# Two column pieces of the last layer share one accumulator bank for 18 of 24 blocks

## The chip, the cores and the metric

The kernel runs on all 8 NeuronCores of one Trainium2 chip, each with a TensorE (PE, matrix multiply), a VectorE (DVE), a ScalarE (ACT), a GpSimd (POOL) and a SyncE (SP, which issues DMAs). Each core computes 256 of the 2048 rows with the same weights; the cores exchange nothing. The metric is device time in microseconds of the slowest core.

## What is computed

```python
deep = silu(x @ deep1_w + deep1_b)
deep = silu(deep @ deep2_w + deep2_b)
linear = x @ linear_w + linear_b
cross = (x * (x @ cross_w.T) + cross_b) @ proj_w + proj_b
combined = concatenate([linear, deep, cross], axis=-1)          # 2048 x 3072
combined = (combined - bn_mean) * rsqrt(bn_var + 1e-3) * bn_gamma + bn_beta
out = silu(combined @ out_w + out_b)                            # 2048 x 1024
out = (out - mean(out)) * rsqrt(var(out) + 1e-6) * ln_gamma + ln_beta
```

Rows 2048, all widths 1024, everything in float32.

## The kernel before

Float32 products are made of three passes: each operand is split into a high part and a low rest, and hi x hi, hi x lo and lo x hi are summed. ScalarE writes the high part (L395 for a weight chunk), VectorE the rest (L496). Weights come as a stream of chunks of 128 x 1024 that SP loads into a ring of six, `w_raw`, and that are split into a second ring of six, `w_split`.

Five layers (deep1, cross, deep2, proj, linear) come first, 8 tiles each; a tile takes one of the 8 PSUM banks of 512 columns in turn, so the last layer's tiles 32 to 39 stand in banks 0 to 7. ScalarE and VectorE read each bank back (`lows` in L421, then L519, which raises `norm_ready`), and the rest is written in L547.

The last layer (out_w) works the other way round: the activations are the stationary operand, out_w the moving one, and the result has rows in partitions. It has 24 blocks `q` of 128 inputs, and the core's 256 rows are two halves `r` of 128. Its 2 x 1024 sums are cut into pieces, each with a bank of its own, `Z_PIECES` (row half, first column, end, bank). For each block and row half `z_step` issues three matmuls for each piece: hi x w_hi (L353) and hi x w_lo (L354) piece by piece, then lo x w_hi (L356) for all the pieces.

The order is written out by hand. In blocks 0 to 17 (the main part) every block goes through row half 0 and row half 1, and raises `chunk_done` at its end. The last `TAIL` = 6 blocks (the tail) are done piece by piece: piece 0's six blocks, then piece 1's, and so on, each raising `z_done` at its end, so that one piece is finished by the other engines while the next is summed.

For a finished piece VectorE adds the bias in PSUM (`add_out_bias`, L566), ScalarE takes silu into `y` (L475), and VectorE takes statistics (L573). Once a row half is complete, VectorE combines them (L578) and centres (L580), GpSimd takes the root (L649, L650), and VectorE finishes (L589) what SP stores. VectorE's queue stands in the order of the code: all splits, pieces 0 and 1, centre of half 0, its first finish, piece 2 and so on.

Of the kernel before, what the change touches and what calls it, by code (L numbers as in the profile page):

```python
# [18 lines left out]
R = ROWS // CORES  # L19
RT = R // P  # L20
K = D // P
N = 512
BANKS = 8
# [4 lines left out]
TILES = len(LAYERS) * K  # L28
CHUNKS = TILES + 3 * K
TAIL = 6  # L30
# [11 lines left out]
ALU = mybir.AluOpType  # L42
# [6 lines left out]

Z_PIECES = ((0, 0, 512, 0), (0, 512, 1024, 1), (1, 0, 512, 2), (1, 512, 768, 3), (1, 768, 1024, 4))


STORES = ((0, 0, 512), (0, 512, 1024), (1, 0, 256), (1, 256, 640), (1, 640, 1024))
# [11 lines left out]
def lead_steps(piece):  # L67

    c, lo, hi = piece
    for at in range(lo, hi, P):  # L70
        if c % 2:
            yield 2 * (c // 2) + at // P % 2, WIDE + at // (2 * P)
        else:
            yield 2 * (c // 2) + at // (WIDE * P), at // P % WIDE


def split_count(c):

    return len(LEAD) - K + c + 1 if c else 3


def rec_tower(nc, x_t, stream, params, rows, out):
    ctx = ExitStack()
    with ctx:  # L84
        def sb(name, shape, dt=F32):
            return ctx.enter_context(nc.sbuf_tensor(name, shape, dt))

        def sem(name):
            return ctx.enter_context(nc.semaphore(name))
# [17 lines left out]
        x_prod = sb("x_prod", [P, RING, R])  # L107
        silu_out = sb("silu_out", [P, RING, R])
        vals = sb("vals", [P, RING, R])
        y = sb("y", [P, RT, D])  # L110
        out_bias = sb("out_bias", [P, D])
        ln_gamma = sb("ln_gamma", [P, D])
# [32 lines left out]
        cross_ready = sem("cross_ready")  # L145
        norm_ready = sem("norm_ready")
        val_hi = sem("val_hi")
        act_ready = sem("act_ready")
        z_done = sem("z_done")
        z_biased = sem("z_biased")  # L150
        silu_z = sem("silu_z")
        stats_ready = sem("stats_ready")
# [6 lines left out]
        def layer_of(t):  # L159
            return LAYERS[t // K], t % K  # L160

        def z_out(piece):
            r, lo, hi, b = piece
            return bank[:, b, 0:hi - lo]

        def pieces_of(r):
            return [(i, p) for i, p in enumerate(Z_PIECES) if p[0] == r]

        def wait_tile(eng, t):

# [5 lines left out]
        def wait_chunk_used(eng, c):  # L176
            if c < OUTER:
                eng.wait_ge(chunk_done, c + 1)
            elif c < K:
                eng.wait_ge(first_layer_done, WIDE if c == OUTER else K)  # L180
            else:
                eng.wait_ge(chunk_done, OUTER + c - K + 1)

        def x_piece_of(k):
            return next(i for i, (lo, hi) in enumerate(X_PIECES) if lo <= k < hi)
# [16 lines left out]
        def norm_count(layer, m):  # L202
            return NORMED.index(layer) * K + m + 1
# [7 lines left out]
        def wait_bank_read(eng, t):  # L211

            layer, m = layer_of(t)
            if layer in TOTALLED:
                eng.wait_ge(total_ready, TOTALLED.index(layer) * K + m + 1)
            else:
                eng.wait_ge(norm_ready, norm_count(layer, m))
# [57 lines left out]
        @block.tensor  # L275
        def _(pe):
            def hi_step(b, w, act, k):

                return nc.tensor.matmul(bank[:, b, :], w, act[:, k, :, :].rearrange("p h r -> p (h r)"),  # L279
                                        start=k == 0, stop=k == K - 1)  # L280

            def lo_step(b, w, act, k):

                return nc.tensor.matmul(bank[:, b, 0:R], w, act[:, k, 0, :], start=False, stop=False)  # L284

            def feature_step(b, hi, lo, act, k):

                if k == 0:
                    hi_step(b, hi, act, k)
                    return lo_step(b, lo, act, k)  # L290
                lo_step(b, lo, act, k)
                return hi_step(b, hi, act, k)


            pe.wait_ge(ones_ready, 1)
            for _ in range(WARM):
                nc.tensor.matmul(bank[:, 0, 0:P], ones[:, :], ones[:, :], start=True, stop=True)

            def first_tile(k, m):

                at = m % WIDE * 2 * P + k % 2 * P if m >= WIDE else k % 2 * N + m * P
                c = 2 * (k // 2) + m // WIDE
                return (w_split[:, c % SPLIT, h, at:at + P] for h in range(2))


            for i, piece in enumerate(LEAD):
                c, _, upto = piece
                if c >= OUTER:
                    continue
                steps = sorted(lead_steps(piece))  # L310
                pe.wait_ge(w_hi, i + 1)
                pe.wait_ge(x_ready, x_piece_of(steps[-1][0]) + 1)
                for k, m in steps:
                    w, _ = first_tile(k, m)
                    hi_step(m, w, x_split, k)
                pe.wait_ge(w_ready, i + 1)
                for k, m in steps:
                    _, w = first_tile(k, m)
                    last = lo_step(m, w, x_split, k)
                if upto == D:  # L320
                    last.then_inc(chunk_done, 1)
            for m in range(K):
                if m % WIDE == 0:
                    pe.wait_ge(w_ready, split_count(OUTER + m // WIDE))
                    pe.wait_ge(x_ready, len(X_PIECES))
                for k in range(OUTER, K):
                    hi, lo = first_tile(k, m)
                    last = feature_step(m, hi, lo, x_split, k)
                last.then_inc(first_layer_done, 1)


            for t in range(K, TILES):
                layer, m = layer_of(t)

                pe.wait_ge(w_ready, split_count(t))

                wait_bank_read(pe, t - BANKS)
                if m == 0 and layer in ("deep2", "proj"):

                    pe.wait_ge(act_ready, K * (LAYERS.index("deep1" if layer == "deep2" else "cross") + 1))  # L340
                hi, lo = (w_split[:, t % SPLIT, h, :].rearrange("p (k f) -> p k f", k=K) for h in range(2))
                for k in range(K):
                    last = feature_step(t % BANKS, hi[:, k, :], lo[:, k, :], source[layer], k)
                last.then_inc(chunk_done, 1)


            def z_step(q, pieces):

                act, k, r = dest[NORMED[q // K]], q % K, pieces[0][0]
                hi, lo = (act[:, k, h, r * P:(r + 1) * P] for h in range(2))  # L350
                w_hi_part, w_lo_part = (w_split[:, (TILES + q) % SPLIT, h, :] for h in range(2))
                for p in pieces:
                    nc.tensor.matmul(z_out(p), hi, w_hi_part[:, p[1]:p[2]], start=q == 0, stop=False)  # L353
                    nc.tensor.matmul(z_out(p), hi, w_lo_part[:, p[1]:p[2]], start=False, stop=False)  # L354
                for p in pieces:
                    last = nc.tensor.matmul(z_out(p), lo, w_hi_part[:, p[1]:p[2]], start=False, stop=q == 3 * K - 1)  # L356
                return last


            wait_bank_read(pe, TILES - BANKS + len(Z_PIECES) - 1)  # L360
            for q in range(3 * K - TAIL):
                if q % K == 0:

                    pe.wait_ge(act_ready, K * (LAYERS.index(NORMED[q // K]) + 1))
                pe.wait_ge(w_ready, split_count(TILES + q))
                for r in range(RT):
                    last = z_step(q, [p for _, p in pieces_of(r)])
                last.then_inc(chunk_done, 1)

            for i, piece in enumerate(Z_PIECES):  # L370
                for q in range(3 * K - TAIL, 3 * K):
                    if i == 0:
                        pe.wait_ge(w_ready, split_count(TILES + q))
                    last = z_step(q, [piece])
                last.then_inc(z_done, 1)


# [1 line left out]
        def _(act):  # L379
# [90 lines left out]

            for i, piece in enumerate(Z_PIECES):
                r, lo, hi, _ = piece
# [6 lines left out]
        def _(dve):  # L479
# [82 lines left out]

            def add_out_bias(i):
                piece = Z_PIECES[i]
                dve.wait_ge(z_done, i + 1)
                nc.vector.tensor_tensor(z_out(piece), z_out(piece), out_bias[:, piece[1]:piece[2]],  # L566
                                        ALU.add).then_inc(z_biased, 1)

            def piece_stats(i):
                r, lo, hi, _ = Z_PIECES[i]  # L570
                dve.wait_ge(silu_z, i + 1)
# [19 lines left out]


            dve.wait_ge(ln_loaded, 48)
            for i in (0, 1):
                add_out_bias(i)
                piece_stats(i)
# [5 lines left out]
            for i in (3, 4):  # L602
                add_out_bias(i)
                piece_stats(i)
# [89 lines left out]
```

## Time and profile before

| | us |
|---|---|
| median of 3 runs | 199.12 (198.71 to 200.55) |
| profiled execution | 201.52 |
| its span on the slowest core (core 6) | 199.7 |
| spans of the other cores | 196.8 to 197.9 |
| TensorE busy on core 6 | 186.5 (93%) |
| main part of the last layer, first matmul to the tail's first | 125.42 to 175.56 |
| tail, first matmul to the last one's start | 175.56 to 192.02 |

The span runs from a core's first instruction to its last; some 1.8 us of the execution lie outside it. All times inside are counted from the start of the span. A matmul's row gives its start and a modelled duration, and matmuls overlap: the next one starts before the one before has ended by this account. What a stretch of matmuls takes is therefore read from the starts.

### The profile page before, as it was taken

How to read it: one execution, taken by the hardware profiler on the slowest of the kernel's cores; microseconds unless marked ns; L12 is line 12 of the kernel's file. 1: busy time of each engine (PE TensorE's matmuls, PEld its weight loads, DVE VectorE, ACT ScalarE, POOL GpSimd, SP SyncE). 2: the span in 40 equal slices, each digit the busy share in tenths (PEclk: the TensorE clock that was granted, in tenths of full speed). 3: DMA queues.
4: the chain of work that ended last, by engine and by line, in shares of the span. 5: the costliest groups of instructions: out<-in, count | busy, mean ns of one | idle time of the engine just before them, and what ended most of it. 6: DMA issues, size and time to landing. Idle time of an engine off the chain costs nothing.

```text
span 199.7 us, 2753 instructions; the slowest of 8 cores (196.8 to 199.7 us)
## 1 busy us (share of the span) xinstructions
PE 186.5 (93%) x1018; PEld 161.7 (81%) x1018; DVE 128.7 (64%) x191; ACT 110.8 (55%) x183; POOL 13.6 (7%) x24
## 2 busy tenths in 40 slices
PE   7499995999999999999999999999999999999950
PEld 7488884888888888888888888888888888888840
DVE  1265668669999787789677776854433444334784
ACT  3354666899888767786766667833344334421120
POOL 2381000030000000000000000000000000000311
PEclk9789999699999999999999999999999999999995
DMA  4999998839986856458866564698666670000023
GB/s 46 323 278 298 322 304 256 290 15 257 386 285 197 249 197 203 141 186 210 218 201 201 187 183 175 202 282 240 187 164 194 199 204 10 0 3 0 0 107 105
DMA packets 13357, 37.47 MB, mean 188 GB/s; under 512 B 1296, under 2 KB 5008, under 8 KB 13344
## 3 DMA queue, kind: packets, MB, share of 16 engines
q1 hardware_dynamic: 12880, 35.66, 58.5%
q0 software_dynamic: 464, 1.64, 3.8%
q8 instruction: 8, 0.13, 0.3%
q14 instruction: 5, 0.04, 0.1%
HBM read 36.25 MB, written 1.05 MB: 187 GB/s over the span
## 4 chain that ended last, share of the span: by engine, by line
PE 75%; DMA 11%; DVE 6%; SPq 2%; ACT 2%; issue 1%; POOL 1%; POOLq 1%; DVEq 0%
PE bank L279 31%; PE bank L284 15%; DMA w_raw<-stream 11%; PE bank L353 10%; PE bank L354 10%; PE bank L356 10%; DVE w_split L496 2%; SPq L263 1%; DVE stats L573 1%; DVE bank L566 1%; SPq L244 1%; POOLq L84 1%; POOL rstd L649 1%; ACT y L475 1%; DVE y L589 1%
## 5 line engine op out<-in xcount | busy, mean ns | idle before, releaser
L496 DVE TENSOR_TENSOR w_split<-w_raw,w_split 128x1024 fp32r<-128x1024 f32 x56 | 68.4, 1224 | 37.0 <-ACT w_split L395 36.9
L395 ACT ACTIVATE w_split<-w_raw 128x1024 fp32r<-128x1024 f32 x56 | 58.9, 1053 | 30.5 <-PE bank L356 29.2
L279 PE MATMUL bank<-x_split,w_split 128*128 128x512 f32 x192 | 65.3, 411 | 4.8 <-ACT w_split L387 2.6
L279 PEld LDWEIGHTS bank<-x_split,w_split 128*128 128x128 f32 x192 | 35.9, 196 | 12.2 <-ACT w_split L387 2.9
L284 PE MATMUL bank<-x_split,w_split 128*128 128x256 f32 x192 | 45.7, 286 | 0.0
L284 PEld LDWEIGHTS bank<-x_split,w_split 128*128 128x128 f32 x192 | 35.1, 195 | 2.4 <-DVE w_split L488 0.2
L279 PE MATMUL bank<-cross_split,w_split 128*128 128x512 f32 x64 | 22.0, 396 | 0.0
L279 PE MATMUL bank<-h_split,w_split 128*128 128x512 f32 x64 | 22.0, 396 | 0.0
L488 DVE TENSOR_TENSOR w_split<-w_raw,w_split 128x1024 fp32r<-128x1024 f32 (+2 forms) x11 | 10.3, 935 | 11.0 <-ACT w_split L387 10.9
L284 PE MATMUL bank<-h_split,w_split 128*128 128x256 f32 x64 | 16.5, 279 | 0.0
L284 PE MATMUL bank<-cross_split,w_split 128*128 128x256 f32 x64 | 16.5, 279 | 0.0
L421 ACT ACTIVATE lows<-bank,shift,scale 128x256 f32<-128x256 f32 x16 | 9.0, 561 | 12.7 <-PE bank L279 12.7
L387 ACT ACTIVATE w_split<-w_raw 128x1024 fp32r<-128x1024 f32 (+2 forms) x11 | 9.1, 826 | 10.7 <-DMA w_raw<-stream 10.5
L353 PE MATMUL bank<-w_split,h_split 128*128 128x512 f32 (+1 forms) x40 | 13.8, 347 | 0.0
L354 PE MATMUL bank<-w_split,h_split 128*128 128x512 f32 (+1 forms) x40 | 13.7, 347 | 0.0
L353 PE MATMUL bank<-w_split,proj_norm 128*128 128x512 f32 (+1 forms) x40 | 13.6, 349 | 0.0
L353 PE MATMUL bank<-w_split,deep_norm 128*128 128x512 f32 (+1 forms) x40 | 13.6, 349 | 0.0
L279 PEld LDWEIGHTS bank<-cross_split,w_split 128*128 128x128 f32 x64 | 11.5, 188 | 2.2
L279 PEld LDWEIGHTS bank<-h_split,w_split 128*128 128x128 f32 x64 | 11.5, 188 | 2.2
L354 PE MATMUL bank<-w_split,proj_norm 128*128 128x512 f32 (+1 forms) x40 | 13.2, 349 | 0.0
L354 PE MATMUL bank<-w_split,deep_norm 128*128 128x512 f32 (+1 forms) x40 | 13.2, 349 | 0.0
L356 PE MATMUL bank<-w_split,h_split 128*128 128x512 f32 (+1 forms) x40 | 12.9, 347 | 0.0
(64 smaller groups left out, 232.7 us busy)
## 6 DMA issues: line engine op xcount, KB each, us to landing
w_raw<-stream SPq DMA_DIRECT2D x62, 512.0 KB, 4.9
w_raw<-stream SPq DMA_DIRECT2D x3, 256.0 KB, 6.9
x_raw<-x_t SPq DMA_DIRECT2D x3, 256.0 KB, 10.8
out_bias<-rows POOLq DMA_DIRECT2D x1, 512.0 KB, 6.0
ln_gamma<-rows POOLq DMA_DIRECT2D x1, 512.0 KB, 7.7
ln_beta<-rows POOLq DMA_DIRECT2D x1, 512.0 KB, 10.2
out<-y SPq DMA_DIRECT2D x2, 256.0 KB, 2.1
out<-y SPq DMA_DIRECT2D x2, 192.0 KB, 1.9
```

The source lines that it names most:

```text
L84: with ctx:
L244: sp.dma_start(x_raw[:, lo:hi, :], x_t[lo:hi].rearrange("k p r -> p k r")).then_inc(x_loaded[i], 16)
L279: return nc.tensor.matmul(bank[:, b, :], w, act[:, k, :, :].rearrange("p h r -> p (h r)"), start=k == 0, stop=k == K - 1)
L284: return nc.tensor.matmul(bank[:, b, 0:R], w, act[:, k, 0, :], start=False, stop=False)
L353: nc.tensor.matmul(z_out(p), hi, w_hi_part[:, p[1]:p[2]], start=q == 0, stop=False)
L354: nc.tensor.matmul(z_out(p), hi, w_lo_part[:, p[1]:p[2]], start=False, stop=False)
L356: last = nc.tensor.matmul(z_out(p), lo, w_hi_part[:, p[1]:p[2]], start=False, stop=q == 3 * K - 1)
L387: nc.scalar.activation(lead(w_split[:, :, 0, :], i), lead(w_raw, i), ACT.Copy).then_inc(w_hi, 1)
L395: nc.scalar.activation(w_split[:, c % SPLIT, 0, :], w_raw[:, c % RAW, :], ACT.Copy).then_inc(w_hi, 1)
L421: done = nc.scalar.activation(low, part, ACT.Identity, bias=shift[:, at:at + 1], scale=scale[:, at:at + 1])
L488: nc.vector.tensor_tensor(lead(w_split[:, :, 1, :], i), lead(w_raw, i), lead(w_split[:, :, 0, :], i).bitcast(F32), ALU.subtract).then_inc( ...
L496: nc.vector.tensor_tensor(w_split[:, c % SPLIT, 1, :], w_raw[:, c % RAW, :], w_split[:, c % SPLIT, 0, :].bitcast(F32), ALU.subtract).then_ ...
```

## The change

For blocks 0 to 17 the two pieces of row half 1 that are 256 wide become one piece of 512 columns, `WHOLE`, in bank 3. In the tail they are two pieces again, with sums of their own in banks 4 and 5, which start at block 18. VectorE adds what stands in bank 3 to the bias, once, into `base`, which takes the place of part of `x_prod`; the bias adds of the pieces 3 and 4 then read `base` in place of the bias.

```diff
-Z_PIECES = ((0, 0, 512, 0), (0, 512, 1024, 1), (1, 0, 512, 2), (1, 512, 768, 3), (1, 768, 1024, 4))
+Z_PIECES = ((0, 0, 512, 0), (0, 512, 1024, 1), (1, 0, 512, 2), (1, 512, 768, 4), (1, 768, 1024, 5))
+WHOLE = (1, 512, 1024, 3)
+Z_MAIN = Z_PIECES[:3] + (WHOLE,)
...
+        base = x_prod[:, 0:N // R, :].rearrange("p a r -> p (a r)")
...
-        def pieces_of(r):
-            return [(i, p) for i, p in enumerate(Z_PIECES) if p[0] == r]
+        def main_pieces(r):
+            return [p for p in Z_MAIN if p[0] == r]
...
+            tail = 3 * K - TAIL
-            def z_step(q, pieces):
+            def z_step(q, pieces, first=0):
...
-                    nc.tensor.matmul(z_out(p), hi, w_hi_part[:, p[1]:p[2]], start=q == 0, stop=False)
+                    nc.tensor.matmul(z_out(p), hi, w_hi_part[:, p[1]:p[2]], start=q == first, stop=False)
...
-            wait_bank_read(pe, TILES - BANKS + len(Z_PIECES) - 1)
+            wait_bank_read(pe, TILES - BANKS + max(p[3] for p in Z_PIECES))
...
-                    last = z_step(q, [p for _, p in pieces_of(r)])
+                    last = z_step(q, main_pieces(r))
...
-                    last = z_step(q, [piece])
+                    last = z_step(q, [piece], 0 if piece in Z_MAIN else tail)
...
             def add_out_bias(i):
                 piece = Z_PIECES[i]
+                _, lo, hi, _ = piece
+                bias = out_bias[:, lo:hi]
+                if piece not in Z_MAIN:
+                    dve.wait_ge(base_ready, 1)
+                    bias = base[:, lo - WHOLE[1]:hi - WHOLE[1]]
                 dve.wait_ge(z_done, i + 1)
...
+            def add_base():
+                dve.wait_ge(cross_ready, K)
+                wait_chunk_used(dve, TILES + 3 * K - TAIL - 1)
+                nc.vector.tensor_tensor(base, z_out(WHOLE), out_bias[:, WHOLE[1]:WHOLE[2]],
+                                        ALU.add).then_inc(base_ready, 1)
...
             dve.wait_ge(ln_loaded, 48)
+            add_base()
             for i in (0, 1):
                 add_out_bias(i)
```

TensorE, block 1 of the main part (row half 0, then row half 1), before; the name behind the arrow is the weights and the activations, the size that of the result:

```order
L353 MATMUL bank<-w_split,deep_norm 128x512 [waits w_ready]
L354 MATMUL bank<-w_split,deep_norm 128x512
L353 MATMUL bank<-w_split,deep_norm 128x512
L354 MATMUL bank<-w_split,deep_norm 128x512
L356 MATMUL bank<-w_split,deep_norm 128x512 x2
L353 MATMUL bank<-w_split,deep_norm 128x512
L354 MATMUL bank<-w_split,deep_norm 128x512
L353 MATMUL bank<-w_split,deep_norm 128x256
L354 MATMUL bank<-w_split,deep_norm 128x256
L353 MATMUL bank<-w_split,deep_norm 128x256
L354 MATMUL bank<-w_split,deep_norm 128x256
L356 MATMUL bank<-w_split,deep_norm 128x512
L356 MATMUL bank<-w_split,deep_norm 128x256 x2
```

The same block now (L361, L362 and L364 are the same three lines of `z_step`):

```order
L361 MATMUL bank<-w_split,deep_norm 128x512 [waits w_ready]
L362 MATMUL bank<-w_split,deep_norm 128x512
L361 MATMUL bank<-w_split,deep_norm 128x512
L362 MATMUL bank<-w_split,deep_norm 128x512
L364 MATMUL bank<-w_split,deep_norm 128x512 x2
L361 MATMUL bank<-w_split,deep_norm 128x512
L362 MATMUL bank<-w_split,deep_norm 128x512
L361 MATMUL bank<-w_split,deep_norm 128x512
L362 MATMUL bank<-w_split,deep_norm 128x512
L364 MATMUL bank<-w_split,deep_norm 128x512 x2
```

Row half 1 has six matmuls instead of nine, and its two halves read alike. VectorE, from the last splits to the first bias add, and the pieces 3 and 4, before:

```order
L496 TENSOR_TENSOR w_split<-w_raw,w_split 128x1024 [waits w_hi] x19
L566 TENSOR_TENSOR bank<-bank,out_bias 128x512 [waits z_done,ln_loaded]
...
L566 TENSOR_TENSOR bank<-bank,out_bias 128x256 [waits z_done]
L573 BN_STATS stats<-y 128x6 [waits silu_z]
L566 TENSOR_TENSOR bank<-bank,out_bias 128x256 [waits z_done]
```

The same places now, where `x_prod` is `base` (L505 is the split, L580 the bias add, L593 the statistics):

```order
L505 TENSOR_TENSOR w_split<-w_raw,w_split 128x1024 [waits w_hi] x19
L586 TENSOR_TENSOR x_prod<-bank,out_bias 128x512 [waits chunk_done,cross_ready,ln_loaded]
L580 TENSOR_TENSOR bank<-bank,out_bias 128x512 [waits z_done]
...
L580 TENSOR_TENSOR bank<-bank,x_prod 128x256 [waits z_done,base_ready]
L593 BN_STATS stats<-y 128x6 [waits silu_z]
L580 TENSOR_TENSOR bank<-bank,x_prod 128x256 [waits z_done,base_ready]
```

One add is new, between the last split and the first bias add, and the adds of the pieces 3 and 4 wait for one signal more.

## Rows read from the trace of the kernel before

**Rows 1.** The page: busy time, granted clock in 40 slices, chain by engine and line.

```profile
PE 186.5 (93%) x1018; PEld 161.7 (81%) x1018; DVE 128.7 (64%) x191; ACT 110.8 (55%) x183; POOL 13.6 (7%) x24
...
PEclk9789999699999999999999999999999999999995
...
PE bank L279 31%; PE bank L284 15%; DMA w_raw<-stream 11%; PE bank L353 10%; PE bank L354 10%; PE bank L356 10%; DVE w_split L496 2%; SPq L263 1%; DVE stats L573 1%; DVE bank L566 1%; SPq L244 1%; POOLq L84 1%; POOL rstd L649 1%; ACT y L475 1%; DVE y L589 1%
```

**Rows 2.** Stretches of core 6: busy time by engine, granted clock, DMA share, GB/s.

```profile
125.40:175.50 50.10, 50.10 (x271) 43.25 (x270) 24.78 (x23) 21.00 (x22) 0.00 (x0) 1.00 0.57 165
175.60:187.80 12.20, 12.20 (x56) 10.10 (x55) 5.68 (x9) 2.26 (x3) 1.22 (x1) 1.00 0.01 1
```

**Rows 3.** Waits: who for whom, us in total, times, longest.

```profile
ACT w_split L395 <- PE bank L356: 29.2, 17, 1.7
...
ACT w_split L395 <- DMA w_raw<-stream: 1.1, 3, 0.7
```

**Rows 4.** Timeline of PE, blocks 0 and 1: start, duration, engine, line.

```profile
125.42 0.39 PE L353 MATMUL bank<-w_split,deep_norm 128*128 128x512 f32 x1
...
126.79 0.39 PE L353 MATMUL bank<-w_split,deep_norm 128*128 128x512 f32 x1
...
127.24 0.28 PE L353 MATMUL bank<-w_split,deep_norm 128*128 128x256 f32 x1
...
128.19 0.40 PE L353 MATMUL bank<-w_split,deep_norm 128*128 128x512 f32 x1
...
129.57 0.39 PE L353 MATMUL bank<-w_split,deep_norm 128*128 128x512 f32 x1
```

**Rows 5.** Timeline of PE, the tail's first matmul to its last.

```profile
175.56 0.40 PE L353 MATMUL bank<-w_split,h_split 128*128 128x512 f32 x1
...
176.72 0.39 PE L356 MATMUL bank<-w_split,h_split 128*128 128x512 f32 x1
176.95 0.39 PE L353 MATMUL bank<-w_split,h_split 128*128 128x512 f32 x1
...
178.99 0.39 PE L353 MATMUL bank<-w_split,h_split 128*128 128x512 f32 x1
...
179.44 0.39 PE L356 MATMUL bank<-w_split,h_split 128*128 128x512 f32 x1
...
183.52 0.39 PE L356 MATMUL bank<-w_split,h_split 128*128 128x512 f32 x1
...
187.83 0.28 PE L353 MATMUL bank<-w_split,h_split 128*128 128x256 f32 x1
...
192.02 0.28 PE L356 MATMUL bank<-w_split,h_split 128*128 128x256 f32 x1
```

**Rows 6.** Timeline of DVE in the tail; in brackets its idle time before.

```profile
176.91 1.23 DVE L496 TENSOR_TENSOR w_split<-w_raw,w_split 128x1024 fp32r<-128x1024 f32 x1 [1.56 <-ACT w_split L395]
179.94 0.70 DVE L566 TENSOR_TENSOR bank<-bank,out_bias 128x512 f32<-128x512 f32 x1 [1.80 <-PE bank L356]
...
183.95 0.70 DVE L566 TENSOR_TENSOR bank<-bank,out_bias 128x512 f32<-128x512 f32 x1 [1.89 <-PE bank L356]
...
191.18 0.41 DVE L566 TENSOR_TENSOR bank<-bank,out_bias 128x256 f32<-128x256 f32 x1
192.04 0.43 DVE L573 BATCH_NORM_STATS2 stats<-y 128x6 f32<-128x256 f32 x1 [0.45 <-ACT y L475]
192.39 0.42 DVE L566 TENSOR_TENSOR bank<-bank,out_bias 128x256 f32<-128x256 f32 x1
```

**Rows 7.** Timeline of DVE, the reading of tile 37's bank.

```profile
120.63 0.48 DVE L519 SCALAR_TENSOR_TENSOR vals<-bank,scale,lows 128x256 f32<-128x256 f32 x1 [0.30 <-ACT lows L421]
```

**Rows 8.** Spans and granted clock of two cores; core 6 from 10 to 40 us.

```profile
core 6: 199.7 us, clock 0.973
core 7: 196.8 us, clock 0.994
...
10.00:40.00 30.00, 27.82 (x146) 23.83 (x146) 19.57 (x25) 19.08 (x31) 5.30 (x8) 0.92 0.94 291
```

More of the change, by code:

```diff
@@ L149, in rec_tower @@
         z_done = sem("z_done")
+        base_ready = sem("base_ready")
         z_biased = sem("z_biased")
@@ L352, in z_step @@
                 for p in pieces:
-                    nc.tensor.matmul(z_out(p), hi, w_hi_part[:, p[1]:p[2]], start=q == 0, stop=False)
+                    nc.tensor.matmul(z_out(p), hi, w_hi_part[:, p[1]:p[2]], start=q == first, stop=False)
                     nc.tensor.matmul(z_out(p), hi, w_lo_part[:, p[1]:p[2]], start=False, stop=False)
                 for p in pieces:
-                    last = nc.tensor.matmul(z_out(p), lo, w_hi_part[:, p[1]:p[2]], start=False, stop=q == 3 * K - 1)
-                return last
-            wait_bank_read(pe, TILES - BANKS + len(Z_PIECES) - 1)
-            for q in range(3 * K - TAIL):
+                    last = nc.tensor.matmul(z_out(p), lo, w_hi_part[:, p[1]:p[2]], start=False,
+                                            stop=q == (tail - 1 if p is WHOLE else 3 * K - 1))
+                return last
+            wait_bank_read(pe, TILES - BANKS + max(p[3] for p in Z_PIECES))
+            for q in range(tail):
                 if q % K == 0:
@@ L366, in _ @@
                 for r in range(RT):
-                    last = z_step(q, [p for _, p in pieces_of(r)])
+                    last = z_step(q, main_pieces(r))
                 last.then_inc(chunk_done, 1)
             for i, piece in enumerate(Z_PIECES):
-                for q in range(3 * K - TAIL, 3 * K):
+                for q in range(tail, 3 * K):
                     if i == 0:
                         pe.wait_ge(w_ready, split_count(TILES + q))
-                    last = z_step(q, [piece])
+                    last = z_step(q, [piece], 0 if piece in Z_MAIN else tail)
                 last.then_inc(z_done, 1)
@@ L564, in add_out_bias @@
                 piece = Z_PIECES[i]
-                dve.wait_ge(z_done, i + 1)
-                nc.vector.tensor_tensor(z_out(piece), z_out(piece), out_bias[:, piece[1]:piece[2]],
-                                        ALU.add).then_inc(z_biased, 1)
+                _, lo, hi, _ = piece
[3 more added lines that the diff above has]
+                    bias = base[:, lo - WHOLE[1]:hi - WHOLE[1]]
+                dve.wait_ge(z_done, i + 1)
+                nc.vector.tensor_tensor(z_out(piece), z_out(piece), bias, ALU.add).then_inc(z_biased, 1)
+            def add_base():
[3 more added lines that the diff above has]
+                                        ALU.add).then_inc(base_ready, 1)
             def piece_stats(i):
```

## The prediction

> **What bounds the kernel now.** I read the page first: the busy line and the chain of waits [rows 1]. TensorE is busy for 186.5 of 199.7 us and the chain that ended last stands 75% on it; 30% of the span is the last layer's three matmul lines, L353, L354 and L356. Then the stretches of that layer [rows 2]: TensorE is busy in all of the 50.1 us of the main part (blocks 0 to 17) and in all of the 12.2 us after it, at a granted clock of 1.00, the 2.4 GHz level. Then the waits [rows 3]: the splitting of weights, which feeds TensorE, idles 29.2 us on TensorE itself (17 times) and 1.1 us on DMA. So nothing feeds this stage late; TensorE's own rhythm sets it, and what counts is the distance from one matmul's start to the next, not the busy time of one (0.39 us is drawn for a matmul whose successor starts 0.23 us later).
>
> That rhythm is in the timeline of TensorE. A block is two halves, one for each half of the core's rows: row half 0 is six matmuls of 512 columns, row half 1 is three of 512 and six of 256. In block 0, half 0 goes from 125.42 to 126.79 (1.37 us) and half 1 from 126.79 to 128.19 (1.40 us); in block 1 half 0 takes from 128.19 to 129.57 (1.38 us) [rows 4]. Blocks 1 to 17 repeat the last pattern, 17 times in 175.56 - 128.19 = 47.37 us, 2.786 us each [rows 4, 5]. All 18 take 175.56 - 125.42 = 50.14 us.
>
> **What a matmul costs by its width.** In the tail the pieces run one after another, so both widths stand alone. Between 176.72 and 187.83 lie 49 matmuls of 512 columns: 11.11 / 49 = 0.2267 us each. Between 187.83 and 192.02 lie 35 of 256 columns: 4.19 / 35 = 0.1197 us [rows 5]. Two of 256 cost 0.2394 us, 0.0127 more than one of 512 over the same columns: a share of each matmul does not shrink with its width. There is a second effect: the tail's first six matmuls of 512, which come right behind matmuls of 256, take 176.95 - 175.56 = 1.39 us instead of 6 x 0.2267 = 1.36 [rows 5], so a stretch of 256s makes the 512s behind it about 0.03 us late as well. Block 0's half 0, with no 256s of this layer ahead of it, takes 1.37 [rows 4].
>
> **TensorE's part of the change.** Of each of the 18 blocks, half 1 becomes six matmuls of 512 columns into one bank more, like half 0: 12 matmuls where 15 were, 54 fewer in all, with as many weight loads fewer, and the columns unchanged. The main part becomes 216 matmuls of 512: 216 x 0.2267 = 48.97 us. Saved: 50.14 - 48.97 = 1.17 us. The tail's first six lose their lateness too: 0.03 us. Bounds for the new half: 1.36 us (the tail's rhythm) and 1.40 us (as half 1 now, no gain at all from the merging). I take 1.36, since those rows are the same three lines, the same width and the same clock in 49 repeats.
>
> First the rows say that a matmul has a fixed cost of about 0.013 us here. The Trainium skill, page "TensorE: Matmul & The Clock Gate", section "Back-to-back issue gap", puts an isolated warm matmul at its columns over the clock plus 2.5 ns; by that the estimate for 54 matmuls fewer would be 0.14 us instead of 1.17. The trace does not agree with 2.5 ns: it shows 0.1197 us for 256 columns and 0.2267 for 512 [rows 5], where that formula gives an estimate of 0.109 and 0.216.
>
> **Start of the layer.** The pieces now reach up to bank 5 instead of 4, so TensorE's first matmul waits for one more tile of the layer before (the reading of tile 37's bank instead of 36's). That reading is the one at 120.63, done at 121.11 [rows 7]; TensorE comes at 125.42. Cover: 4.3 us, cost nothing.
>
> **DVE's part.** New is one add of bank 3 and the bias into `base`, 128x512, as long as the bias add of a 512 piece: 0.70 us [rows 6]. It stands in DVE's queue behind the last split, which ends at 176.91 + 1.23 = 178.14, and ahead of the first piece's bias add at 179.94, before which DVE sits idle for 1.80 us [rows 6]. It waits for the end of the main part, which also released that last split, so it can start at once and ends about 178.84, on a scale that shifts as a whole by the saving. Cost nothing while 1.80 us of idle time cover 0.70; beyond that there is 1.89 us of idle time more ahead of piece 1's add. The last split itself is not behind it: TensorE needs block 23 at 178.99 [rows 5], 0.85 us after it is there, as before.
>
> The bias adds of pieces 3 and 4 read `base` instead of the bias row, from the same memory at the same size, 0.41 us. Each waits for one signal more, long given. Queued behind them on DVE are the statistics of the same piece, and behind these all that ends the kernel. The price of a second signal: piece 0's add, with two waits, starts 179.94 - (179.44 + 0.39) = 0.11 us after the matmul it needs, piece 1's, with one, 183.95 - (183.52 + 0.39) = 0.04 [rows 5, 6]: 0.07 us. For piece 3 it is hidden (its matmuls end by 190.2, DVE comes at 191.18). For piece 4 the matmuls end at 192.02 + 0.28 = 192.30, so with 0.11 us the add could start at 192.41 instead of 192.39, where the statistics of piece 3 hold it [rows 6]: 0.02 us. Between 0 and 0.07 I take 0.02, because DVE is still at work there.
>
> **Sum.** 1.17 + 0.03 - 0.02 = 1.18 us less. Everything behind the main part hangs on TensorE's end of pieces 1 and 4 and moves with it; the stores at the end change nothing. The profiled execution took 201.52 us (span 199.7); it would take 200.3. That execution is slower than the median of the runs, 199.12, since its core 6 had a granted clock of 0.92 early on [rows 8]; the saving lies where the clock is full and holds for both, so the median becomes 199.12 - 1.18 = **197.9 us**, 0.6% less. About 1% is what a measurement of this kernel can tell from no change: the three runs span 198.71 to 200.55.
>
> **Rivals.** (1) The merging saves hardly anything. Read side by side, half 0 with six matmuls takes 1.38 us in block 1 and half 1 with nine takes 2.786 - 1.38 = 1.40: nearly equal, and if six of 512 cost 1.39 wherever they stand in a block, the saving is 18 x 0.01, say 0.1 to 0.2 us, and the time 199.0. Against it: block 0's half 0 and the tail, which show that half 0 is slow because of the 256s ahead of it. This is also where the 2.5 ns of the Trainium skill would lead. Chance 0.12.
>
> (2) Slower: the granted clock falls in the main part. The gain of 1.18 us is eaten when the mean granted clock over the 49 us falls to about 0.976, and the kernel is over 1% slower (3.2 us in all lost) from about 0.94; core 6 lost 0.08 x 30 = 2.4 us between 10 and 40 us in that way, and the cores' means run from 0.973 to 0.994 [rows 8]. Against it: 12.2 us of 512s alone, at the very rhythm expected, kept 1.00 [rows 2]. Chance 0.04; at 0.93 the time would be about 201.5.
>
> (3) The new add runs into the first bias adds. It decides from 1.80 us of delay on, and ahead of piece 1 only from 3.7 us on; to be slower than before it would take 4.9 us, seven times the add. Chance 0.02, some 199.3.
>
> That the pieces are not merged is excluded by the order of instructions, where half 1 of a block has six matmuls of 512 columns and none of 256.
>
> **How the numbers follow.** Forecast 0.77, rivals 0.12, 0.04 and 0.02, and 0.05 for a faster rhythm of 512s than any row shows. The range: the runs lay up to 0.4 us below their median and 1.4 above, so 197.9 - 0.7 = 197.2 below, and above it reaches past rival 1 to 199.2. Faster by over 1% (under 197.1): 0.08; slower by over 1%: 0.04; within 1%: 0.88.
>
> **What the profile will show.** The main part takes 49.0 us from its first matmul to the tail's first, every interval 0.227, and half 0 no longer 1.38 to 1.39 but 1.36; PE has 54 matmuls fewer; a 128x512 add of 0.70 us stands on DVE between the last split and piece 0's bias add, with about 1.1 us of idle time left behind it; the time from the tail's first matmul to the last bias add stays at 16.8 us. The prediction is wrong if half 1 with six matmuls takes more than 1.38 us, if the granted clock is under 1.00 there, or if TensorE waits in the main part for weights, which now must come every 2.72 us.

## The result and the profile after

Over 20 runs of each the changed kernel takes 199.25 us (median) and the kernel before 199.83; the ratio is 0.9943, with a 95% interval of 0.9921 to 0.9964. That is 0.57% less, 1.1 us of 199. The ratio leaves out as slow six of the changed kernel's 20 runs (five of 200.6 to 201.5 us, and one of 221.7 us whose one die had a mean granted clock of 0.81 to 0.85), the medians leave out none (without the six, the changed kernel's is 198.77). By the medians alone the difference is 0.58 us, or 0.3%, so the times by themselves say little more than that the kernel is not slower; how large the gain is rests on the traces below. The three runs known ahead of the prediction had a median of 199.12, 0.7 us under that of all runs of the kernel before.

The profiled execution took 198.66 us, 2.86 less than the one before, but most of that is not the change: core 6 began the last layer at 123.53 us instead of 125.42 [rows 4], and of what runs ahead of that nothing was edited. What answers to the change is counted from there.

The page of the changed kernel: busy time, granted clock in 40 slices, and the chain by line.

```profile
PE 184.3 (94%) x964; PEld 158.2 (80%) x964; DVE 129.1 (66%) x192; ACT 110.6 (56%) x183; POOL 12.8 (7%) x24
...
PEclk9879999999999999999999999999999999999996
...
PE bank L285 30%; PE bank L290 15%; DMA w_raw<-stream 10%; PE bank L361 10%; PE bank L364 10%; PE bank L362 10%; SPq L269 3%; SPq L250 1%; DVE bank L580 1%; DVE stats L593 1%; POOLq L88 1%; POOL rstd L670 1%; ACT y L484 1%; DVE y L609 1%; DVE w_split L497 1%
```

TensorE has 54 matmuls fewer (964 for 1018 [rows 1]), and the chain stands on the same lines. Its timeline, from the last matmul of the layer before through block 0, and from the tail's first matmul to its last:

```profile
123.30 0.40 PE L285 MATMUL bank<-x_split,w_split 128*128 128x512 f32 x1
123.53 0.39 PE L361 MATMUL bank<-w_split,deep_norm 128*128 128x512 f32 x1
...
124.90 0.39 PE L361 MATMUL bank<-w_split,deep_norm 128*128 128x512 f32 x1
...
126.26 0.39 PE L361 MATMUL bank<-w_split,deep_norm 128*128 128x512 f32 x1
...
172.50 0.39 PE L361 MATMUL bank<-w_split,h_split 128*128 128x512 f32 x1
...
188.93 0.28 PE L364 MATMUL bank<-w_split,h_split 128*128 128x256 f32 x1
```

Both halves of a block take 1.36 to 1.37 us, where half 1 took 1.40 and half 0 behind it 1.38 [rows 4]. The main part takes 172.50 - 123.53 = 48.97 us instead of 50.14. The other cores agree: on all eight it is 48.96 to 48.97 us now, and 50.13 to 50.15 before. The tail takes 16.43 us from its first matmul to its last instead of 16.46 [rows 5]. The first matmul follows the layer before after 0.23 us, so the wait for one bank more cost nothing. Stretches of core 6, main part and tail (busy time of PE, PEld, DVE, ACT, POOL, then granted clock, DMA share, GB/s):

```profile
123.50:172.50 49.00, 49.00 (x218) 40.57 (x216) 24.79 (x23) 20.98 (x22) 0.00 (x0) 1.00 0.54 164
172.50:189.30 16.80, 16.71 (x91) 14.41 (x89) 9.72 (x17) 3.24 (x5) 1.78 (x2) 1.00 0.09 32
```

TensorE is busy in all of the main part at a granted clock of 1.00, as before [rows 2]. DVE from the last split to the last bias add, its idle time in brackets:

```profile
173.85 1.23 DVE L505 TENSOR_TENSOR w_split<-w_raw,w_split 128x1024 fp32r<-128x1024 f32 x1 [1.50 <-ACT w_split L404]
174.99 0.68 DVE L586 TENSOR_TENSOR x_prod<-bank,out_bias 128x512 f32<-128x512 f32 x1
176.78 0.70 DVE L580 TENSOR_TENSOR bank<-bank,out_bias 128x512 f32<-128x512 f32 x1 [1.10 <-PE bank L364]
...
188.09 0.41 DVE L580 TENSOR_TENSOR bank<-bank,x_prod 128x256 f32<-128x256 f32 x1
188.96 0.43 DVE L593 BATCH_NORM_STATS2 stats<-y 128x6 f32<-128x256 f32 x1 [0.45 <-ACT y L484]
189.32 0.43 DVE L580 TENSOR_TENSOR bank<-bank,x_prod 128x256 f32<-128x256 f32 x1
```

The new add (L586) takes 0.68 us right behind the last split, and 1.10 us of the 1.80 us of idle time [rows 6] are left behind it. The last bias add starts 189.32 - 172.50 = 16.82 us after the tail's first matmul; before it was 16.83.

### The profile page after: what moved, and what is told of

Same layout as the page of the kernel before. It is cut to its first block, busy times and chain, and to the rows that moved or that the text cites. A ratio compares the mean times of both kernels' runs of the same rounds, so it can differ in the third digit from the quotient of the medians.

```text
span 196.9 us, 2648 instructions; the slowest of 8 cores (194.7 to 196.9 us)
## 1 busy us (share of the span) xinstructions
PE 184.3 (94%) x964; PEld 158.2 (80%) x964; DVE 129.1 (66%) x192; ACT 110.6 (56%) x183; POOL 12.8 (7%) x24
## 4 chain that ended last, share of the span: by engine, by line
PE 75%; DMA 10%; DVE 4%; SPq 4%; ACT 2%; issue 1%; POOL 1%; POOLq 1%; DVEq 0%
PE bank L285 30%; PE bank L290 15%; DMA w_raw<-stream 10%; PE bank L361 10%; PE bank L364 10%; PE bank L362 10%; SPq L269 3%; SPq L250 1%; DVE bank L580 1%; DVE stats L593 1%; POOLq L88 1%; POOL rstd L670 1%; ACT y L484 1%; DVE y L609 1%; DVE w_split L497 1%
## 5 line engine op out<-in xcount | busy, mean ns | idle before, releaser
L505 DVE TENSOR_TENSOR w_split<-w_raw,w_split 128x1024 fp32r<-128x1024 f32 x56 | 68.5, 1224 | 35.3 <-ACT w_split L404 35.0
L285 PE MATMUL bank<-x_split,w_split 128*128 128x512 f32 x192 | 63.9, 405 | 3.9 <-ACT w_split L396 2.1
L290 PE MATMUL bank<-x_split,w_split 128*128 128x256 f32 x192 | 45.1, 283 | 0.0
L285 PEld LDWEIGHTS bank<-x_split,w_split 128*128 128x128 f32 x192 | 35.4, 194 | 11.1 <-ACT w_split L396 2.7
L290 PEld LDWEIGHTS bank<-x_split,w_split 128*128 128x128 f32 x192 | 34.5, 192 | 2.4 <-DVE w_split L497 0.2
L362 PE MATMUL bank<-w_split,h_split 128*128 128x512 f32 (+1 forms) x38 | 13.5, 356 | 0.0
L361 PE MATMUL bank<-w_split,h_split 128*128 128x512 f32 (+1 forms) x38 | 13.5, 356 | 0.0
L285 PEld LDWEIGHTS bank<-cross_split,w_split 128*128 128x128 f32 x64 | 11.5, 188 | 2.2
L285 PEld LDWEIGHTS bank<-h_split,w_split 128*128 128x128 f32 x64 | 11.5, 188 | 2.1
L364 PE MATMUL bank<-w_split,h_split 128*128 128x512 f32 (+1 forms) x38 | 12.9, 356 | 0.0
L523 DVE TENSOR_TENSOR totals<-bank,lows 128x256 f32<-128x256 f32 x24 | 10.1, 420 | 3.9 <-ACT lows L425 3.9
L290 PEld LDWEIGHTS bank<-h_split,w_split 128*128 128x128 f32 x64 | 12.1, 189 | 0.7
L290 PEld LDWEIGHTS bank<-cross_split,w_split 128*128 128x128 f32 x64 | 12.1, 189 | 0.7
L361 PE MATMUL bank<-w_split,deep_norm 128*128 128x512 f32 x32 | 12.5, 389 | 0.0
```

What stands on the lines that cost most here:

```text
L505: nc.vector.tensor_tensor(w_split[:, c % SPLIT, 1, :], w_raw[:, c % RAW, :], w_split[:, c % SPLIT, 0, :].bitcast(F32), ALU.subtract).then_ ...
L523: nc.vector.tensor_tensor(total, part, low, ALU.add).then_inc(total_ready, 1)
```

## The experiments

All readings are starts in the timeline of TensorE or DVE on the core that is named; the main part is counted from the last layer's first matmul to the tail's first, and on the cores named its granted clock was 1.00 throughout. Runs without a ratio were executed once or three times, and only their traces are read.

**The width alone, undone.**

```diff
+            def cuts(p):
+                return [(512, 768), (768, 1024)] if p is WHOLE else [(p[1], p[2])]
...
-                for p in pieces:
-                    nc.tensor.matmul(z_out(p), hi, w_hi_part[:, p[1]:p[2]], start=q == first, stop=False)
...
+                parts = [(p, a, b) for p in pieces for a, b in cuts(p)] if 0 < q < tail else [(p, p[1], p[2]) for p in pieces]
...
+                for p, a, b in parts:
+                    nc.tensor.matmul(part(p, a, b), hi, w_hi_part[:, a:b], start=q == first and a == p[1], stop=False)
...
```

Expected: 

> The changed kernel, but in blocks 1 to 17 the shared piece is again summed by matmuls of 256 columns, two for one, into the two halves of the same bank; banks, base add and bias adds stay as changed. Theory (the saving is the matmuls' width and nothing else): blocks 1 to 17 take 2.786 us again and block 0 2.72, so the main part takes 2.72 + 17 x 2.786 = 50.08 us, 1.11 more than the changed kernel, and the ratio to the kernel before is 1.000. Rival (the saving comes from the banks or the bias path): main part 48.97 us, ratio 0.994.

Core 1, block 0 to the start of block 2, and the tail's first matmul:

```profile
123.08 0.39 PE L370 MATMUL bank<-w_split,deep_norm 128*128 128x512 f32 x1
...
125.81 0.39 PE L370 MATMUL bank<-w_split,deep_norm 128*128 128x512 f32 x1
...
127.62 0.28 PE L370 MATMUL bank<-w_split,deep_norm 128*128 128x256 f32 x1
...
128.57 0.40 PE L370 MATMUL bank<-w_split,deep_norm 128*128 128x512 f32 x1
...
173.15 0.40 PE L370 MATMUL bank<-w_split,h_split 128*128 128x512 f32 x1
```

Main part 173.15 - 123.08 = 50.07 us, against 50.08 expected; ratio 0.9997 (0.9966 to 1.0029) to the kernel before. The banks, the new add and the bias path stayed, and the saving is gone: it is the cutting into 256s. That is narrower matmuls and, with them, 51 more of them and of their weight loads; no run here parts the two.

**All 256.** Against the run above, whose edit of `z_step` stays:

```diff
             def cuts(p):
-                return [(512, 768), (768, 1024)] if p is WHOLE else [(p[1], p[2])]
+                return [(p[1], p[1] + 256), (p[1] + 256, p[2])]
```

Expected: 

> In blocks 1 to 17 every piece of both row halves is summed by matmuls of 256 columns, 24 in a block. Theory (two separate costs: 0.0127 us for each split of a 512, and some 0.03 us a block where 512s follow a run of 256s, which is gone here): 24 x 0.1197 = 2.873 us a block, main part 2.72 + 17 x 2.873 = 51.56 us. Rival (one cost in proportion to the number of 256s, 0.066 / 3 = 0.022 us for each split 512): 2.72 + 12 x 0.022 = 2.984 us a block, main part 53.4 us.

Core 4, the last layer's first matmul, the starts of block 1 and 2, the tail's first:

```profile
124.12 0.39 PE L370 MATMUL bank<-w_split,deep_norm 128*128 128x512 f32 x1
...
126.85 0.28 PE L370 MATMUL bank<-w_split,deep_norm 128*128 128x256 f32 x1
...
129.72 0.28 PE L370 MATMUL bank<-w_split,deep_norm 128*128 128x256 f32 x1
...
175.80 0.40 PE L370 MATMUL bank<-w_split,h_split 128*128 128x512 f32 x1
```

Main part 51.68 us (theory 51.56, rival 53.4): (175.80 - 126.85) / 17 = 2.879 us a block, 0.1200 for each matmul of 256. A price of 0.022 us for each split does not fit: twelve splits cost 2.879 - 2.720 = 0.159 us, 0.0133 each. A fixed price per matmul does, but so would a pace of 0.12 us that matmuls in a row cannot undercut, since nothing but 256s stands here; the section on the prediction comes back to this.

**The same matmuls in another order.** Twice, on the kernel before:

```diff
-                for r in range(RT):
-                    last = z_step(q, [p for _, p in pieces_of(r)])
...
+                wide = steps(0, Z_PIECES[0:2]) + steps(1, Z_PIECES[2:3])
+                narrow = steps(1, Z_PIECES[3:5])
+                line = [s for pair in zip(wide, narrow) for s in pair] + wide[len(narrow):]
...
```

Expected: 

> The kernel before with the same 15 matmuls in every block, but in another order: each of the six of 256 columns behind one of 512, then the last three of 512. Theory (the 0.03 us a block belong to a run of several 256s): 9 x 0.2267 + 6 x 0.1197 = 2.758 us a block, main part 49.65 us, half-way between the two kernels. Rival (they belong to every step from 256 to 512): 2.786 us a block or more, main part 50.1 us or more.

Core 0, the first matmul (31 of one line, of both widths, stand merged) and the tail's first:

```profile
123.08 5.99 PE L379 MATMUL bank<-w_split,deep_norm 128*128 128x512 f32 x31
...
173.48 0.39 PE L353 MATMUL bank<-w_split,h_split 128*128 128x512 f32 x1
```

Main part 50.40 us, 2.800 a block: the theory (49.65) falls, the rival (50.1 or more) holds. Single 256s between 512s make the 512s late as well, 2.800 - 2.758 = 0.042 us for six steps from 256 to 512, more than the 0.028 of the kernel before with its two. Six cores agree on 50.40 us, the other two took 50.28, so the order alone does not fix the price to the last 0.01 us a block. The second order counts the steps:

```diff
-                line = [s for pair in zip(wide, narrow) for s in pair] + wide[len(narrow):]
+                line = wide + narrow
```

Expected: 

> The kernel before with the same 15 matmuls in every block, the nine of 512 columns first and the six of 256 behind them: one step from 256 to 512 in a block where the kernel before has two and the alternating order six. Theory (each such step costs about the same, 0.014 us, half of the 0.028 of the kernel before): 2.758 + 0.014 = 2.772 us a block, main part 49.9 us. Rival (a block pays the 0.03 us once, whenever it holds 256s and 512s): 2.786 us a block, main part 50.1 us.

**Half 0 in 256s**, the run of 256s twice as long and one step, against the first experiment:

```diff
             def cuts(p):
-                return [(512, 768), (768, 1024)] if p is WHOLE else [(p[1], p[2])]
+                return [(p[1], p[1] + 256), (p[1] + 256, p[2])] if p[0] == 0 else [(p[1], p[2])]
```

Expected: 

> The changed kernel, but in blocks 1 to 17 row half 0 is summed by twelve matmuls of 256 columns; half 1 keeps its six of 512: one step from 256 to 512 in a block, behind a run twice as long. Without any step 12 x 0.1197 + 6 x 0.2267 = 2.797 us a block. Theory (0.014 us for a step, however long the run): 2.811 us a block, main part 2.72 + 17 x 2.811 = 50.5 us. Rival (the cost grows with the number of 256s, 0.028 for six, 0.056 for twelve): 2.853 us a block, main part 51.2 us.

Both are read on core 0, where the main part was granted 1.00; over the span the cores' mean clocks were 0.92 to 0.96, so the times of the two are not used. The grouped order, first matmul and the tail's first:

```profile
125.02 6.17 PE L379 MATMUL bank<-w_split,deep_norm 128*128 128x512 f32 x32
...
175.04 0.40 PE L353 MATMUL bank<-w_split,h_split 128*128 128x512 f32 x1
```

Half 0 in 256s, blocks 0, 1 and 2 and the tail's first:

```profile
125.17 0.40 PE L370 MATMUL bank<-w_split,deep_norm 128*128 128x512 f32 x1
...
127.91 0.28 PE L370 MATMUL bank<-w_split,deep_norm 128*128 128x256 f32 x1
128.02 0.28 PE L371 MATMUL bank<-w_split,deep_norm 128*128 128x256 f32 x1
128.14 0.28 PE L370 MATMUL bank<-w_split,deep_norm 128*128 128x256 f32 x1
...
130.73 0.28 PE L370 MATMUL bank<-w_split,deep_norm 128*128 128x256 f32 x1
...
175.85 0.39 PE L370 MATMUL bank<-w_split,h_split 128*128 128x512 f32 x1
```

Grouped: 50.02 us, 2.779 a block, 0.021 over the 2.758 of widths alone; it lies between theory (0.014) and rival (0.028), and neither holds. Half 0 in 256s: 50.68 us, (175.85 - 127.91) / 17 = 2.820, 0.023 over 2.797; the rival that grows with the number of 256s (0.056) is out, the theory's 0.014 is too small. So a step behind six or twelve 256s costs 0.021 to 0.023 us, one behind a single 256 some 0.007, and neither count of steps nor count of 256s alone gives the price.

**384 and 128 for 512**, against the first experiment:

```diff
             def cuts(p):
-                return [(512, 768), (768, 1024)] if p is WHOLE else [(p[1], p[2])]
+                return [(512, 896), (896, 1024)] if p is WHOLE else [(p[1], p[2])]
```

Expected: 

> The changed kernel, but in blocks 1 to 17 the shared piece is summed by one matmul of 384 columns and one of 128 for each of 512. Theory (a fixed 0.013 us a matmul and a constant time per column, 0.107 us for 256): 0.173 us for 384 and 0.066 us for 128, together 0.239, so a block takes 2.76 to 2.79 us and the main part 49.6 to 50.2 us. Rival (a floor of about 0.12 us below 256 columns, as the weight load would set it): 128 columns cost 0.12 us, the pair 0.293, a block 2.92 us, main part 52.4 us.

Core 7, the first matmul, half 1 of block 1 from its first 384 on, and the tail's first:

```profile
122.73 0.40 PE L370 MATMUL bank<-w_split,deep_norm 128*128 128x512 f32 x1
...
127.28 0.33 PE L370 MATMUL bank<-w_split,deep_norm 128*128 128x384 f32 x1
127.45 0.34 PE L371 MATMUL bank<-w_split,deep_norm 128*128 128x384 f32 x1
127.63 0.22 PE L370 MATMUL bank<-w_split,deep_norm 128*128 128x128 f32 x1
127.69 0.27 PE L371 MATMUL bank<-w_split,deep_norm 128*128 128x128 f32 x1
127.80 0.68 PE L373 MATMUL bank<-w_split,deep_norm 128*128 128x512 f32 x3
128.32 0.45 PE L370 MATMUL bank<-w_split,deep_norm 128*128 128x512 f32 x1
128.61 0.40 PE L371 MATMUL bank<-w_split,deep_norm 128*128 128x512 f32 x1
...
175.47 0.45 PE L370 MATMUL bank<-w_split,h_split 128*128 128x512 f32 x1
```

Main part 52.74 us: the rival (52.4) holds, the theory (49.6 to 50.2) falls for the 128. The 384 takes 0.17 to 0.18 us, near the line through 256 and 512 (0.173). The 128 shows 0.06 us to the next start, but the next matmul then takes longer: the second 128 0.11 us, the 512 at 128.32 0.29 instead of 0.23. Over the block a 128 costs about as much as a 256 in a row of 256s; the last section has the sum.

**The new add twice, and at another place.**

```diff
+        spare = x_prod[:, N // R:RING, :].rearrange("p a r -> p (a r)")
...
+                nc.vector.tensor_tensor(spare, z_out(WHOLE), out_bias[:, WHOLE[1]:WHOLE[2]], ALU.add)
                 nc.vector.tensor_tensor(base, z_out(WHOLE), out_bias[:, WHOLE[1]:WHOLE[2]],
...
```

Expected: 

> The changed kernel with the new add done twice, the first time into unused memory. Theory (the add lies in DVE's idle time): DVE's idle time ahead of piece 0's bias add falls from 1.10 to 0.4 us, the last bias add still starts 16.82 us after the tail's first matmul, no change in the end. Rival (the add is on the path): 0.7 us more from the tail's first matmul to the last bias add.

DVE on core 0, where the tail's first matmul starts at 172.95:

```profile
175.44 0.68 DVE L587 TENSOR_TENSOR x_prod<-bank,out_bias 128x512 f32<-128x512 f32 x1
176.04 0.68 DVE L588 TENSOR_TENSOR x_prod<-bank,out_bias 128x512 f32<-128x512 f32 x1
177.23 0.70 DVE L581 TENSOR_TENSOR bank<-bank,out_bias 128x512 f32<-128x512 f32 x1 [0.50 <-PE bank L365]
...
189.77 0.43 DVE L581 TENSOR_TENSOR bank<-bank,x_prod 128x256 f32<-128x256 f32 x1
```

0.50 us of idle time are left (expected 0.4: the second add starts 0.60 us behind the first) and the last bias add starts 16.82 us after the tail's first matmul, as without it. The second, moved:

```diff
             dve.wait_ge(ln_loaded, 48)
-            add_base()
...
+            add_base()
             for i in (3, 4):
                 add_out_bias(i)
```

Expected: 

> The changed kernel with the new add moved from ahead of piece 0's bias add to just ahead of piece 3's, where DVE has no idle time. Theory (it is free only by its place): the last bias add starts some 0.66 us later, 17.5 us after the tail's first matmul, and about half of the saving is gone, ratio to the kernel before 0.997 to 0.998. Rival (DVE has slack there too): 16.8 us, ratio 0.994.

DVE on core 1, where the tail's first matmul starts at 172.61:

```profile
188.20 0.67 DVE L586 TENSOR_TENSOR x_prod<-bank,out_bias 128x512 f32<-128x512 f32 x1
188.91 0.43 DVE L580 TENSOR_TENSOR bank<-bank,x_prod 128x256 f32<-128x256 f32 x1
...
190.14 0.42 DVE L580 TENSOR_TENSOR bank<-bank,x_prod 128x256 f32<-128x256 f32 x1
```

17.53 us, 0.71 more (expected 0.66); ratio 0.9978 (0.9941 to 1.0014), where the trace's share of the saving left, 1.18 - 0.71 = 0.47 us, would be 0.9976. The interval alone would not separate it from the changed kernel; the trace does.

**The second wait.**

```diff
-                if piece not in Z_MAIN:
+                if i == 2:
                     dve.wait_ge(base_ready, 1)
+                if piece not in Z_MAIN:
```

Expected: 

> The changed kernel with the wait for the new add's signal once, ahead of piece 2's bias add, instead of ahead of those of the pieces 3 and 4. Theory (a second wait costs piece 4's add 0.02 us): the last bias add starts 0.09 us after the end of the last matmul, as in the kernel before, instead of 0.11 us. Rival: no difference, 0.11 us.

Core 1, the last matmul and the last bias add:

```profile
189.99 0.28 PE L364 MATMUL bank<-w_split,h_split 128*128 128x256 f32 x1
...
190.35 0.41 DVE L581 TENSOR_TENSOR bank<-bank,x_prod 128x256 f32<-128x256 f32 x1
```

With the 0.28 us that the trace draws for that matmul the add starts 0.08 us after its end; the changed kernel has 189.32 - (188.93 + 0.28) = 0.11, the kernel before 0.09 [rows 5, 6]. Over all eight cores it is 0.08 to 0.10 us here, 0.08 to 0.10 in the kernel before and 0.11 in the changed one. The theory holds: 0.01 to 0.03 us, too little to be timed.

## Why the prediction was right

**The size.** 1.18 us or 0.6% less was forecast; the ratio shows 0.57% (0.36 to 0.79), about 1.1 us of the 199.12 us it started from, and the traces 1.17 us in the main part. The forecast of the time itself did not come out: the measured median of 199.25 lies 1.35 us above 197.9, and 0.05 above the range. Some 0.7 us of that is the start value, as the three runs behind the 199.12 were on the fast side for this kernel. The rest is scatter from ahead of the last layer, which core 6 alone began 1.89 us apart in the two profiled executions: against 199.83 - 1.18 = 198.65 stands a median of 198.77 over the runs that enter the ratio. That the ratio came so close to the forecast, with an interval of 0.4 points, is in part luck.

**What a matmul costs by its width.** The tail's rhythm carried over to the main part: 48.97 us forecast, 48.97 found, and with the width alone undone all of it came back. That two 256s in a row cost 0.0127 us more than one 512 holds too: it is 0.0133 where nothing but 256s run.

What the runs do not bear out is the step from there to a fixed cost of about 0.013 us in every matmul. With half 0 in 256s, the first 256 behind the 512s takes 128.02 - 127.91 = 0.11 us and the second 0.12, and so in each of the 17 blocks; with the width alone undone, they take 0.1135 and 0.119 in the mean of 17 blocks. Half of a 512's 0.2267 is 0.1133. So a 256 directly behind 512s takes no more than its columns' share of a 512, which leaves no room for a cost that is the same in every matmul; the extra appears from the second of a run on, and in the 512s behind the run. The price in the order counts: over the 2.720 us of the same columns in 512s, each 256 costs 0.0133 us more in the alternating order, 0.0110 in the kernel before, 0.0098 in the grouped order, 0.0083 in runs of twelve and 0.0066 where nothing else runs. The forecast did not need the fixed cost, since its main part is 216 matmuls of 512 at the price read from 512s.

**The lateness of 512s behind 256s**, 0.03 us a block, was read from the order of the kernel before, and there it was right: the halves 0 fell from 1.38 to 1.36 us. Of the main part's 1.17 us some 18 x 3 x 0.0127 = 0.69 are the price of 256s in a row and 17 x 0.028 = 0.48 this lateness (block 0 has no 256s of this layer ahead of it); the parting goes by the rhythm of the tail, and another price for the 256s would draw it elsewhere. What makes either is not settled. The other orders show that the lateness goes by how the 256s stand among the 512s; a count of steps and a count of 256s were both tried and both failed.

**Rival 1** read the halves side by side and had half 0 stay at 1.39 us; the changed kernel's 1.36 rules it out. With it goes, for this stage, where each matmul has its own weight load, the 2.5 ns that the Trainium skill ("TensorE: Matmul & The Clock Gate", section "Back-to-back issue gap") adds to the columns of an isolated warm matmul: 54 fewer would have given, by estimate, 0.14 us.

**Rival 2**: the granted clock stayed at 1.00 in the whole main part. **Rival 3**: the new add is hidden where it stands, even twice over, and costs its whole length where DVE has no idle time.

**The small terms.** The tail's first matmuls gave back 0.03 us. Piece 0's bias add starts 176.78 - 172.50 = 4.28 us after the tail's first matmul instead of 4.38, 0.03 by that and 0.07 by the wait that it lost to the new add; with the add moved to piece 3 that wait is back, and piece 0's add starts at 4.35 us. The second wait on piece 4's add cost 0.01 to 0.03 us, with 0.02 forecast.

No variant here beats the changed kernel by anything that can be timed; the earlier wait would take off some 0.02 us.

## What to carry to other kernels

Where TensorE never waits, read the distance between starts by width from a stretch in which each width stands alone, and not the mean of a mixed group: in a row, 256 columns cost 0.120 us here and 512 cost 0.227. Such prices carry over to a stretch of one width (48.97 us forecast and found), but not to a mixture: by widths alone a block is 2.758 us, and three orders of the same matmuls took 2.779 to 2.800. Sums that are wanted in narrow pieces for the sake of the end can be kept wide until shortly before it, if the one add that joins them falls into idle time of its engine; the place of that add decides, 0 or its full 0.7 us. A stretch that is slow without a wait may be paying for what stands ahead of it, so compare it with the same stretch behind something else before taking its rhythm for a price.

## What the runs showed of the hardware

In a row, 256 and 512 columns cost 0.120 and 0.227 us here, and a 384 cost 0.17 to 0.18; by columns alone, from the 512, a 256 would be 0.113 and a 384 0.170. A 128 would be 0.057 by columns and costs twice that: from the blocks, (2.942 - 9 x 0.2267) / 3 = 0.301 us for 384 and 128 together leave some 0.12 us for the 128, with what it adds to the matmuls behind it, as much as for a 256 in a row. By the start of the next matmul a 128 takes only 0.06 us; the rest appears one matmul later. The Trainium skill, "TensorE: Matmul & The Clock Gate", section "LDWEIGHTS (loading the stationary operand)", gives the load of weights the time of its columns at 1.2 GHz, an estimate of 0.107 us for these 128; a floor of that kind agrees with the 128s, but no run here varied the load itself. The weight loads around the first 128 (core 7), and the busy times of PE and of its weight loads where all are 256 (core 4):

```profile
127.63 0.19 PEld L371 LDWEIGHTS bank<-w_split,deep_norm 128*128 128x128 f32 x1
127.74 0.54 PEld L373 LDWEIGHTS bank<-w_split,deep_norm 128*128 128x128 f32 x3
...
124.10:175.80 51.70, 51.70 (x422) 51.20 (x420) 24.79 (x23) 21.01 (x22) 0.00 (x0) 1.00 0.50 157
```

The two loads start 0.11 us apart, and among 256s the loads are drawn as busy for 51.20 of 51.70 us, where the changed kernel's are for 40.57 of 49.00. Both agree with loads that set the pace of narrow matmuls; it is argued, not shown.
